# First attention's norm, key stack and query projection begun at the end of the preceding turn; sum and seventh expert added to x before the eighth expert

## What was changed

The steps of the first attention of a batch are spread over two turns. The key stack (position 51), the mean (57) and the variance (60) of batch `a1 + 1` are issued in the turn of `a1`; the query projection stands at position 0 and the scaling at 1 of the next turn (5 and 6 before), the query's split and its DMAs behind positions 2 and 3 (7 and 8 before). Scores and all later steps keep their positions. Batch 1 keeps its old places (`TURN_0`). The 12 constant products stay for batch 1 only; in the first attention of batches 2 to 7 there are none. The mask of the next batch keeps its place (44), and one more turn is written out ahead of the end of the loop.

In the experts' sum, GpSimd adds experts 1 to 5. VectorE adds the sum to `x` and then expert 6 to `x` directly, both behind expert 6 and ahead of expert 7; behind expert 7 there remain its gating and its addition to `x`.

```diff
@@ -63,7 +63,12 @@
 
 
 
-NEXT_MASK = FIRST["project"] + 1
+FILL_NEXT = dict(count=44)
+TURN_0 = dict(keys=0, mean0=0, var0=3, scale0=6, query=7, by_query=(18, 19, 21, 22), turn_max=26, by_key=(32, 33, 35, 36),
+              values=39, project=43, mean1=47, var1=50, scale1=53, logits=55)
+TURN = dict(scale0=1, query=2, by_query=(18, 19, 21, 22), turn_max=26, by_key=(32, 33, 35, 36),
+            values=39, project=43, mean1=47, var1=50, scale1=53, logits=55)
+TURN_NEXT = dict(count=44, keys=51, mean0=57, var0=60)
 SPLIT_LATE, GATED_LATE = 1, 0
 TURN_GATES = 3
 
@@ -98,6 +103,17 @@
     return LAST_BESIDE if f is None and a2 is not None else LAST
 
 
+def first_steps(f, a1):
+
+    if a1 is None:
+        return ()
+    if f is None:
+        return ((0, FIRST), (1, FILL_NEXT))
+    if isinstance(f, int) and f == 0:
+        return ((1, TURN_0), (2, TURN_NEXT))
+    return ((a1, TURN),) if last_batch(a1) else ((a1, TURN), (a1 + 1, TURN_NEXT))
+
+
 def is_step(at_pos, kind, c, every):
 
     return 0 <= at_pos < POSITIONS and FFN[at_pos][0] == kind and FFN[at_pos][2] % every == c
@@ -109,8 +125,9 @@
     turn(0, 1, None, None)
     turn(1, 2, 0, None)
     turn(2, 3, 1, 0)
-    with eng.Fori(3, B - 1) as b:
+    with eng.Fori(3, B - 2) as b:
         turn(b, b + 1, b - 1, b - 2)
+    turn(B - 2, B - 1, B - 3, B - 4)
     turn(B - 1, None, B - 2, B - 3)
     turn(None, None, B - 1, B - 2)
     turn(None, None, None, B - 1)
@@ -358,20 +375,19 @@
 
         def turn(f, a1, a2, a3):
             for at_pos in range(POSITIONS):
+                for b, times in first_steps(f, a1):
+                    if at_pos == times.get("keys"):
+                        stack_keys(at[0], b)
+                    if at_pos == times.get("count", POSITIONS) + 2:
+                        stack_mask(at[0], b)
+                    if at_pos == times.get("query", POSITIONS) + 1:
+                        stack_queries(at[0], b, f is None)
+                    if at_pos == times.get("turn_max", POSITIONS) + 1:
+                        stack_max(at[0], b)
                 if a1 is not None:
-                    if at_pos == 0 and not (isinstance(a1, int) and a1 == 0):
-                        stack_keys(at[0], a1)
-                    if f is None and at_pos == FIRST["count"] + 2:
-                        stack_mask(at[0], a1)
-                    if at_pos == NEXT_MASK + 2 and not last_batch(a1):
-                        stack_mask(at[0], a1 + 1)
-                    if at_pos == FIRST["query"] + 1:
-                        stack_queries(at[0], a1, f is None)
                     if f is None and at_pos == LATE_KEYS:
                         store_keys(0)
                         store_keys(1)
-                    if at_pos == FIRST["turn_max"] + 1:
-                        stack_max(at[0], a1)
                     if f is None and at_pos == FIRST["values"]:
                         stack_second_mask()
                 if f is None and a1 is not None and at_pos == POSITIONS - 1:
...
@@ -646,12 +663,14 @@
 
         def attention(c, n, times, at_pos, b, idle):
 
-            if at_pos == times["mean0"]:
+            if at_pos == times.get("mean0"):
                 ln_centre(n, b, c.misc)
-            if at_pos == times["var0"]:
+            if at_pos == times.get("var0"):
                 ln_var(n, b, c.misc2)
-            if at_pos == times["scale0"] - 1:
+            if at_pos == times.get("scale0", 0) - 1:
                 query(c, n, b)
+            if "by_query" not in times:
+                return
             for u in range(4):
                 if at_pos == times["by_query"][u]:
                     scores_by_query(c, b, u, idle)
@@ -672,18 +691,17 @@
             if at_pos == times["var1"]:
                 ln_var(n, b, var_bank)
 
-        def first_attention(at_pos, b):
-            if isinstance(b, int) and b == 1 and at_pos == 0:
+        def first_attention(at_pos, b, times):
+            if isinstance(b, int) and b == 1 and at_pos == times.get("mean0"):
                 pe.wait_ge(s_ld["x"], 32)
-            if isinstance(b, int) and b == 0 and at_pos == FIRST["count"]:
+            if at_pos == times.get("count"):
                 count_masked(b)
-            if at_pos == NEXT_MASK and not last_batch(b):
-                count_masked(b + 1)
-            if at_pos == FIRST["mean0"]:
+            if at_pos == times.get("mean0"):
                 wait_past(pe, s_gz, b)
-            attention(at[0], ln[0], FIRST, at_pos, b, 0 if isinstance(b, int) and b == 0 else IDLE_BY_QUERY)
-            second_norm(at[0], ln[1], FIRST, at_pos, b, at[0].misc, at[0].misc2)
-            if at_pos == FIRST["logits"]:
+            attention(at[0], ln[0], times, at_pos, b, IDLE_BY_QUERY if times is TURN_0 else 0)
+            if "mean1" in times:
+                second_norm(at[0], ln[1], times, at_pos, b, at[0].misc, at[0].misc2)
+            if at_pos == times.get("logits"):
                 logits(b)
 
         def second_attention(at_pos, b, idle):
...
@@ -1083,16 +1105,20 @@
 
             if e < 2:
                 wait_past(dve, s_x2, b)
+            elif e < E - 1:
+                dve.wait_ge(s_acc, (E - 3) * b + (e - 1))
             else:
-                dve.wait_ge(s_acc, (E - 2) * b + (e - 1))
-            if e == E - 1:
-                nc.vector.tensor_tensor(row(x, b), row(x, b), acc[:, :], ALU.add).then_inc(s_xa, 1)
+                dve.wait_ge(s_xa, 2 * b + 2)
             dve.wait_ge(s_y, E * b + (e + 1))
             dve.wait_ge(s_wB, E * b + (e + 1))
             nc.vector.scalar_tensor_tensor(yt if e else acc[:, :], last_y_ps if e == E - 1 else y_ps, b2[:, e:e + 1], wB[e % 2],
                                            ALU.add, ALU.mult).then_inc(s_t, 1)
+            if e == E - 2:
+                nc.vector.tensor_tensor(row(x, b), row(x, b), acc[:, :], ALU.add).then_inc(s_xa, 1)
+                dve.wait_ge(s_xa, 2 * b + 1)
+                dve.wait_ge(s_t, E * b + E - 1)
+                nc.vector.tensor_tensor(row(x, b), row(x, b), yt, ALU.add).then_inc(s_xa, 1)
             if e == E - 1:
-                dve.wait_ge(s_xa, b + 1)
                 dve.wait_ge(s_t, E * b + E)
                 nc.vector.tensor_tensor(row(x, b), row(x, b), yt, ALU.add).then_inc(s_x2, 1)
 
...
@@ -1218,19 +1249,20 @@
 
         def add_expert(b, e):
 
-            wait_past(pool, s_acc, (E - 2) * b + (e - 1))
+            wait_past(pool, s_acc, (E - 3) * b + (e - 1))
             pool.wait_ge(s_t, E * b + (e + 1))
             nc.gpsimd.tensor_tensor(acc[:, :], acc[:, :], yt, ALU.add).then_inc(s_acc, 1)
 
         def turn(f, a1, a2, a3):
             for at_pos in range(POSITIONS + GATED_LATE):
                 if f is not None and is_step(at_pos - GATED_LATE, OUT, HC - 1, HC):
-                    if 0 < FFN[at_pos - GATED_LATE][1] < E - 1:
+                    if 0 < FFN[at_pos - GATED_LATE][1] < E - 2:
                         add_expert(f, FFN[at_pos - GATED_LATE][1])
-                for b, c, n, times in ((a1, at[0], ln[0], FIRST), (a2, at[1], ln[2], SECOND)):
-                    if b is not None:
-                        if at_pos == times["query"]:
-                            stack_values(c, b)
+                for b, times in first_steps(f, a1):
+                    if at_pos == times.get("query"):
+                        stack_values(at[0], b)
+                if a2 is not None and at_pos == SECOND["query"]:
+                    stack_values(at[1], a2)
                 for e in set_up_now(ROUND_SECOND, f, a1, at_pos):
                     second_weights_left(e)
 
```

More of the change, by code:

```diff
@@ L624, in turn @@
                         turn_gates(f)
+                for b, times in first_steps(f, a1):
+                    first_attention(at_pos, b, times)
                 if a1 is not None:
-                    first_attention(at_pos, a1)
                     if f is None and at_pos == 0:
@@ L838, in attention @@
         def attention(c, n, times, at_pos, b, alone):
-            if at_pos == times["mean0"] + 1:
+            if at_pos == times.get("mean0", POSITIONS) + 1:
                 square(n, b, c.misc)
-            if at_pos == times["var0"] + 1:
+            if at_pos == times.get("var0", POSITIONS) + 1:
                 inverse_root(n, b, c.misc2)
-            if at_pos == times["query"] + 1:
+            if at_pos == times.get("query", POSITIONS) + 1:
                 split_query(c, b, alone)
+            if "by_query" not in times:
+                return
             if at_pos == times["turn_max"] + 1:
@@ L862, in turn @@
                         keep_query_weights(0)
-                    attention(at[0], ln[0], FIRST, at_pos, a1, f is None)
+                    for b, times in first_steps(f, a1):
+                        attention(at[0], ln[0], times, at_pos, b, f is None)
                     if f is None and at_pos == LATE_KEYS + 1:
@@ L869, in turn @@
                         load_second_weights(0)
-                    if at_pos == FIRST["mean1"] + 1:
```

(33 more changed lines are left out.)

## The computation

```python
x = x + L0_xattn(layernorm(x), ctx, ctx, ...)      # 16 heads of 8, 64 keys, masks per batch
x = x + L0_ffn(layernorm(x), ...)
#   probs = sigmoid(x @ Wg + bg); weights = probs * (probs > 0.5)
#   h = relu(einsum("td,edh->eth", x, W1) + b1)     # 8 experts, hidden width 512
#   out = einsum("eth,ehd->etd", h, W2) + b2
#   sum over the experts of weights * out
x = x + L1_xattn(layernorm(x), ctx, ctx, ...)      # one mask for all batches
x = x + L1_ffn(layernorm(x), ...)                  # r = sigmoid(xr @ W_r), k = relu(xk @ W_k)^2, r * (k @ W_v)
```

## The kernel as it stood

| | us |
|---|---|
| median of 3 runs (lowest to highest) | 447.93 (447.38 to 449.52) |
| the profiled execution, its own time | 447.81 |
| its span in the trace | 446.0 |
| PE busy | 410.3 (92%) |
| VectorE busy | 308.6 (69%) |
| ScalarE busy | 200.0 (45%) |
| GpSimd busy | 61.5 (14%) |

### Its profile

The page is one execution under the profiler, slowest core; times in us unless marked ns, Lnnn a source line. Parts: engine busy times, 40 slices in busy tenths (PEclk is TensorE's granted clock), DMA queues, the critical chain, the costliest instruction groups (busy, mean ns, idle before and its releaser), DMA issues.

```text
span 446.0 us, 9119 instructions
## 1 busy us (share of the span) xinstructions
PE 410.3 (92%) x3244; PEld 363.5 (82%) x3244; DVE 308.6 (69%) x608; ACT 200.0 (45%) x453; POOL 61.5 (14%) x92
## 2 busy tenths in 40 slices
PE   4989999999999999999998999899999999998985
PEld 2776798788888897889788978898888888877864
DVE  3643655667776689668876888588867796675554
ACT  2012635453645364536444554546453645452222
POOL 0000412240112010300130113011201111112000
PEclk9988999999999999999999999999999999999999
DMA  7683350105020502150025003410332031000200
GB/s 223 136 280 101 77 130 4 38 21 71 7 56 10 74 7 49 29 73 7 20 59 71 6 7 69 60 13 8 71 45 29 6 65 29 11 23 1 35 16 12
DMA packets 25546, 22.87 MB, mean 51 GB/s; under 512 B 10736, under 2 KB 24112, under 8 KB 25008
## 3 DMA queue, kind: packets, MB, share of 16 engines
q1 hardware_dynamic: 23792, 16.57, 20.7%
q10 hardware_dynamic: 1728, 5.94, 4.0%
HBM read 8.25 MB, written 2.10 MB: 23 GB/s over the span
## 4 chain that ended last, share of the span: by engine, by line
issue 38%; PE 32%; DVE 8%; DMA 7%; POOL 6%; ACT 6%; SPq 2%; POOLq 1%; DVEq 0%; ACTq 0%
DMA att_q_stack<-att_q_split 4%; POOL experts_sum L1223 4%; PE hidden L555 2%; PE expert_out L570 2%; PE att_misc L514 2%; PE expert_out L572 2%; PE expert_out L571 2%; PE hidden L557 2%; PE hidden L556 2%; POOL att_v_stack L1215 2%; PE att_scores L486 2%; ACT reluH L819 1%; DMA att_q_stack<-att_negmax_T 1%; PE hidden L592 1%; PE att_scores L519 1%
## 5 line engine op out<-in xcount | busy, mean ns | idle before, releaser
L819 ACT ACTIVATE reluH<-hidden 128x512 fp32r<-128x512 f32 x128 | 75.3, 594 | 98.1 <-PE hidden L557 96.4
L1073 DVE SCALAR_TENSOR_TENSOR reluL<-hidden,reluH 128x512 fp32r<-128x512 f32 x128 | 87.2, 686 | 34.1 <-ACT reluH L819 33.4
L555 PE MATMUL hidden<-ffn_xnH,w1H 128*128 128x256 f32 (+1 forms) x256 | 86.4, 337 | 0.4 <-DVE ffn_xnL L1048 0.4
L1223 POOL TENSOR_TENSOR experts_sum<-experts_sum,rows 128x256 f32<-128x256 f32 x48 | 35.2, 734 | 284.2 <-DVE rows L1092 284.2
L556 PE MATMUL hidden<-ffn_xnL,w1H 128*128 128x256 f32 (+1 forms) x256 | 71.9, 281 | 0.0
L557 PE MATMUL hidden<-ffn_xnH,w1L 128*128 128x256 f32 (+1 forms) x256 | 71.9, 281 | 0.0
L570 PE MATMUL expert_out<-reluH,w2H 128*128 128x256 f32 x224 | 68.8, 307 | 0.0
L572 PE MATMUL expert_out<-reluH,w2L 128*128 128x256 f32 x224 | 63.0, 281 | 0.0
L571 PE MATMUL expert_out<-reluL,w2H 128*128 128x256 f32 x224 | 63.0, 281 | 0.0
L555 PEld LDWEIGHTS hidden<-ffn_xnH,w1H 128*128 128x128 f32 x256 | 48.5, 190 | 3.1 <-issue 0.4
L556 PEld LDWEIGHTS hidden<-ffn_xnL,w1H 128*128 128x128 f32 x256 | 48.6, 190 | 1.5
(11 more groups left out here) (160 smaller groups left out, 785.6 us busy)
## 6 DMA issues: line engine op xcount, KB each, us to landing
att_q_stack<-att_q_split SPq DMA_DIRECT2D x46, 128.0 KB, 4.4
att_q_stack<-mask_rows SPq DMA_DIRECT2D x10, 512.0 KB, 4.8
att_exp<-w_dram ACTq DMA_DIRECT2D x3, 1024.0 KB, 5.6
att_k_stack<-k_parts SPq DMA_DIRECT2D x90, 16.0 KB
weights_staged<-w_dram ACTq DMA_DIRECT2D x1, 1024.0 KB, 11.3
outT_dram<-x SPq DMA_DIRECT2D x8, 128.0 KB, 4.2
x<-xT_dram ACTq DMA_DIRECT2D x1, 896.0 KB, 5.9
rows<-ctxT_dram SPq DMA_DIRECT2D x2, 256.0 KB, 4.4
```

Of the source, the lines that this page charges most:

```text
L555: nc.tensor.matmul(o, w1H[:, e, cols], row(xnH, b % 2), start=True, stop=False)
L819: nc.scalar.activation(rH[e % 2][:, c:c + 2, :].rearrange("p k c -> p (k c)"), hp[c // 2][:, :], ACT.Relu).then_inc(s_rH, 1)
L1073: nc.vector.scalar_tensor_tensor(rL[e % 2][:, c:c + 2, :].rearrange("p k c -> p (k c)"), hp[c // 2][:, :], 0.0, rH[e % 2][:, c:c + 2, :].r ...
L1223: nc.gpsimd.tensor_tensor(acc[:, :], acc[:, :], yt, ALU.add).then_inc(s_acc, 1)
```

## Measured

New time over old: 0.9604, so faster.

The changed kernel takes 430.53 us (430.07 to 430.76), the kernel before, run beside it, 447.98 us: 17.45 us less. The ratio is 0.9604, 95% interval 0.9579 to 0.963. The time lies 1.5 us above the forecast and inside its range.

A forecast was written before the change was run, and what follows sets the result against it. TensorE was taken to set the pace, paying its waits and constant products in full. Gains of 15, 6 and 1 us sum to 22 us; less 3 us, this gave 429 us, range 423 to 437.

The forecast's parts named there:

- The main cause: Ahead of the first attention's scores at position 18: earlier queries and dropped constant products save 6 x 2.5 = 15 us.
- The second gain: At the turn's end: x ready about a microsecond sooner covers nearly all of TensorE's 6.4 us of waits, 6 us.
- the query projection's wait for the logarithm: At the query projection: of TensorE's wait for the logarithm, 2.0 us in seven, another 1 us should be gained.
- The deduction: 3 us taken off: second attention's scores come 2.5 us sooner after their queries' copy; VectorE's work must fit a shorter turn.
- The other side: Second attention's queries 2.5 us late, VectorE's extra 0.66 us addition delaying low parts: about 453 us; chance of slower 0.03.

## Looking back

### Why the prediction was right, and where its steps were not

**The main cause.** The forecast was that computing the first attention's queries earlier (norm at the end of the turn before, projection at the turn's start) and dropping the constant products removes a stretch of 2.5 us ahead of position 18's scores in six turns, 15 us. It does: that position takes 0.75 us instead of 3.35 us, 2.60 us less, 15.6 us in six turns and the bulk of the 17.45 us measured. The stretch was twelve products of constants and then a wait for the queries' DMA, and it needed both halves of the change. With the norm early but the products kept, position 18 took 2.18 us and the kernel 436.96 us, 6.4 us more than with both; with the products dropped but the norm in its old place it took 460.03 us against 447.46 us, because the DMA wait grew from 6.7 to 16.4 us and the granted clock fell to 0.50 behind it in five of the six turns of the profiled execution. Filling a wait with products pays only as long as the wait is there. TensorE: Matmul & The Clock Gate of the Trainium skill states, in the section "What's actually happening", that the throttled clock is the default and activity releases it. By that rule products in a wait help to keep the clock up; the trace agrees, with a granted clock of 1.00 from 73 us to 285 us in the kernel before, where they stood, and 0.50 behind five of six stretches where they were missing.

**The second gain, right in size and credited to the wrong part.** The forecast gave 6 us for x being ready sooner, because the sum and the seventh expert are added ahead of the eighth. The wait for x did shrink, from 6.4 us to 0.4 us, and position 2, where it stands, became 6.9 us shorter over the turns. But the norm's move alone (the old sum kept) takes 5.3 us of this, and the new sum alone 4.1 us: the two parts of the change remove the same wait. With the norm's move alone the kernel took 432.15 us and waited 1.8 us for x; the loop's turns were 43.36 us, against 43.35 us with the new sum. The new sum alone took 443.14 us, 4.3 us less than before. Added to the norm's move it is worth 1.6 us by the medians of two series of runs, at ratios to the kernel before of 0.965 (0.9627 to 0.9674) and 0.9604 (0.9579 to 0.963), intervals that overlap. In the traces it is worth something only outside the loop: above all in the turn of expert batch 6, which has no next norm at its end (43.29 us from one last addition to x to the next, then 42.64 us), and in that of batch 7 (38.67 us, then 38.11 us). The reason is that the moved mean and variance products hold TensorE back by 0.95 us behind expert 6 and in expert 7, and GpSimd's and VectorE's old chain fits into that.

**The moved products, a step that failed.** The forecast took the move of the norm as free and gave it 1 us for the query projection's wait for the logarithm. That wait did fall, from 2.0 to 0.6 us. But the two products cost 0.95 us a turn at positions 57 to 61, and their old places with the logarithm's wait gave back only 0.17 us at positions 3 to 6: 0.8 us lost a turn, against 0.2 us counted as gained. Little came back because TensorE there now waits in other places. Its weight loads stood idle for 0.48 us until a low part of the hidden layer was ready and for 0.41 us until a norm's square was, two steps that stand in order behind the query's split into a high and a low part on VectorE and ScalarE; another wait of 0.33 us for a low part, ahead of that split, is there with the split moved too. With that split moved one position later, position 5 fell from 1.51 to 0.61 us and the loop's turn from 43.35 to 42.72 us. TensorE: Matmul & The Clock Gate of the Trainium skill calls ScalarE and VectorE strictly first in, first out (section "Architectural detail: the array is 16× 32×32, not 1× 128×128"); the trace agrees, a low part whose input was ready at 182.07 us starting at 182.97 us, behind a split that waited 0.55 us.

**The deduction, right in kind and about half its size.** 3 us were taken off for the second attention's queries coming too late and for VectorE's work in a shorter turn. The first did come, in small: position 23, where these queries are needed, grew by about 0.2 us in four turns and by 0.4 us in two, 1.6 us in all, and TensorE waits there for their DMA (0.17 us at 149.32 us). In the kernel before, the first of these scores stand at 201.14 us and the second, which the forecast looked at, at 202.06 us, both without a wait. With the products kept ahead of it the growth is gone. With the query's split moved one position later it is larger in two turns, with waits of 0.51 and 1.07 us. VectorE's share is the wait for low parts just told.

**The sum.** By positions, over all turns: 15.6 us gained at the first attention's scores, 6.9 us at the wait for x, 1.4 us at the norm's old places; 5.6 us lost at its new places and 1.6 us at the second attention's scores. That is 16.7 us; of the 17.8 us by which the span is shorter, 0.8 us more stand ahead of the turns with experts and behind them and 0.3 us at other positions. So the main step was right in mechanism and size, but that the total came out only 1.5 us off is in part luck, as errors cancel: the two main gains were each a little larger than forecast and the deduction too large, against a net loss of 4.2 us at the moved products where 1 us was counted as gained.

**The other side** (the second attention's queries late by the whole 2.5 us and VectorE's extra addition paid in full, 453 us) was seen only in the 1.6 us just named.

### What to carry to other kernels

When two parts of a change aim at waits of the same engine, price them together: a product moved into the place where a slow chain runs hides that chain, and the second remedy is then worth little. A step taken out of a busy stretch returns its time only if the engine doesn't wait there for something behind it in another engine's in-order queue, so look at what ends the next wait before counting it. When a wait ahead of one consumer goes, the next consumer of the same chain of steps comes closer to its own: here the second attention's queries became the next to be late. Filler products go only after the wait that they fill has gone; taken out first, they cost 12.6 us here, and left in afterwards 6.4 us.

### What the runs showed of the hardware that was not expected

- With the constant products dropped and the norm in its old place, an idle stretch of TensorE of 2.3 us was enough for the granted clock to fall from 1.00 to 0.50 in five of six turns of the profiled execution, but not in the sixth: behind the same idle stretch one turn ran at 1.00 and took 45.88 us, another at a mean of 0.87 and took 52.13 us.
- One product of the norm in fp32, which the trace records as two matmuls, costs more than two of the expert matmuls around it. In the changed kernel the mean's product starts at 175.75 us, the expert's next at 176.05 us and the one behind that at 176.35 us, where expert matmuls otherwise start 0.12 us apart: about 0.5 us for one inserted product. Why it costs so much is not shown.
- VectorE's addition of the sum took 0.66 us where a GpSimd operation of 0.46 us had started 0.07 us earlier, 0.55 us where it had started 0.18 us earlier, and 0.42 us with GpSimd idle. SBUF — State Buffer of the Trainium skill (section "SBUF: two separate sides") describes the pair of ports that both engines use as an exclusive lock; by that rule a VectorE operation would stand still until GpSimd's ends. What the trace shows fits this, a loss that shrinks by 0.11 us when GpSimd's operation ends 0.11 us sooner after VectorE's start, but it doesn't show the lock itself.
